# A decoder layer on one core: both score products of a pair on tiles of 32 rows, five pipeline stages, inputs laid out by feature

## The chip, the core and the metric

The kernel runs on one core of a Trainium2 chip. Its engines take their instructions from queues of their own and meet at semaphores: TensorE (PE; PEld is its weight load), VectorE (DVE), ScalarE (ACT), GpSimd (POOL) and SyncE (SP), which here issues all transfers. The metric is the time of one execution on the device in microseconds, as the median of several runs.

## The reference, cut to what matters

One decoder layer on 128 sequences of 64 tokens with 128 features, all in float32. D is the number of features, the layer has 16 heads of 8 features.

```python
x = layernorm(x + attention(x))             # causal softmax, 16 heads of 8
x = layernorm(x + retention(x, ctx))        # below
x = layernorm(x + experts(x))               # below

# retention: q from x, k and v from ctx; q and k turned by position (xpos)
sim  = (q @ k.T) * decay_mask               # per head, 64x64, no softmax
ret  = per_head_normalize(sim @ v)
gate = silu(x @ g_w.T + g_b)
y    = (ret * gate) @ out_w.T + out_b

# experts: 32 experts of 64 hidden units, the best 4 of each token
gates  = sigmoid(x @ expert_sel.T); all but the top 4 set to 0
hidden = relu(einsum('nd,edf->nef', x, keys)) * gates[:, :, None]
y      = einsum('nef,efv->nv', hidden, values)
```

## The kernel before

The 8192 tokens are worked in 16 tiles of 512 tokens, which are 8 sequences or four *pairs* of two. Each tile goes through four stages: self-attention (tile a of a turn), retention (t), the choice of experts with the end of retention (f), and the experts with the last norm (g). `over_tiles` (lines 204 to 216) runs all stages of neighbouring tiles in one turn: turn(i, i-1, i-2, i-3), three turns to fill the pipeline, a loop over 13 turns, three to empty it. The order of each engine's instructions is written out by hand in its own `turn`, and everything that crosses engines waits on a semaphore.

A turn has a *joint part* and then four pairs. In the joint part TensorE turns the inverse row sums (line 380), makes the output projection of attention (391), turns x and ctx from tokens by rows to features by rows (398, 402), and makes the projections q, k, v of tile a (408, 409, 424) and those of retention for tile t (414 to 447). For tile f it makes the variance (385), the output projection of retention (419), the turning of x2 (441) and the selection logits (455). VectorE finds the best four experts at the end of the joint part (801 to 816).

A pair p computes the attention scores of its two sequences: TensorE multiplies q with k_exp, in which GpSimd (`expand`, 886 to 890) has spread k over 8 heads, so that a product over 64 rows gives 8 heads at once (line 474; bank A[1] for the upper 64 rows, A[0] for the lower, four matmuls of 512 columns). In pairs 1 to 3 the second half waits until ScalarE has copied the last pair's result out of A[0] (line 471). VectorE adds the mask (828) and takes the row maximum (831), GpSimd subtracts it (910), ScalarE takes the exponential (641), TensorE transposes (510), ScalarE copies (651), TensorE multiplies with the values (`weighted_values`, 328 to 336), and ScalarE copies the result (663). In the same pair the similarities of retention of tile t are computed (line 499, eight matmuls of 256 columns, banks R[1] and R[0]), multiplied with the decay by VectorE (837), and multiplied with the values (519).

Between these, *blocks* of the experts fill TensorE's queue. There are 16 per tile, each of 128 hidden units: three products of 512 columns give the hidden units (`hidden_of`, 349 to 351, with x2 and the keys split in a high and a low part in f32r), VectorE applies relu and the gate (`gate_block`, 728), and one product of 512 columns in f32 (two instructions in the trace) adds the block's share to the sum (`from_experts`, 363). Block k's expert product comes behind the hidden products of block k+1. The table FILL (233 to 238) says where they stand: ten of a tile in the pairs of the turn in which the tile is f, six in the joint part of the next turn, where it is g.

The eight PSUM banks are A[0], A[1], R[0], R[1], M, two for the hidden units (HB), and Y for the expert sum. SyncE loads x and ctx in their token order, writes the chosen gates to memory and reads them back spread over the partitions, in four parts (GATE_PARTS).

## Time and profile before

| | us |
|---|---|
| median of 3 runs (1147.15 to 1148.31) | 1147.79 |
| the profiled execution | 1147.98 |
| its span, first to last instruction | 1146.2 |
| busy: TensorE, weight load | 1003.3 (88%), 579.3 (51%) |
| busy: VectorE, ScalarE, GpSimd | 737.9 (64%), 482.2 (42%), 465.0 (41%) |

The busy times are sums over the span, so they hide where an engine waits; the order of time shows it. In the rows below a line of the timeline has the start, the duration, the engine, the line of the code, the operation, its output and inputs with their shapes, and how many instructions are put together; what is in square brackets is the engine's idle time before it and what ended it. Matmuls overlap: the distance from start to start is what one costs in a full queue, and the duration is longer.

### The profile page before, as it was taken

The page shows a single profiled execution, that of the slowest core. Times are in us where ns is not written, and L with a number is a line of the kernel's source. Part 1 is how long each engine was busy: PE and PEld are TensorE (multiplying, and loading weights), DVE is VectorE, ACT ScalarE, POOL GpSimd, SP SyncE. Part 2 cuts the span into 40 slices and gives each one's busy share as a digit, 9 for nine tenths or more (in the row PEclk, how much of TensorE's full clock was granted, in tenths as well). Part 3 has the DMA queues.
Part 4 walks back from the last instruction along what each step waited for, and adds up shares of the span by engine and source line. Part 5 has one row for each costly group of instructions (what it writes and reads, how often), then busy time and mean ns, then how long its engine had stood idle before and what let it go on. Part 6 is the DMA issues. An engine that isn't in the chain of part 4 may idle for free.

```text
span 1146.2 us, 23646 instructions
## 1 busy us (share of the span) xinstructions
PE 1003.3 (88%) x8727; PEld 579.3 (51%) x8727; DVE 737.9 (64%) x1707; ACT 482.2 (42%) x1093; POOL 465.0 (41%) x342
## 2 busy tenths in 40 slices
PE   3676799898989999898989989898989989897966
PEld 2244456464555545464555545464555646453543
DVE  1446566867667676767667586776767586765532
ACT  2244534435363544444353544435353544534120
POOL 3335362716254262716345262616345262613100
PEclk9978899999999999999999999999999999999988
DMA  6000070704326070614316080623407080523452
GB/s 144 1 19 2 21 148 11 158 21 102 65 55 121 18 158 10 143 33 90 76 42 134 9 167 9 128 48 75 92 25 151 9 167 9 107 51 68 92 115 53
DMA packets 71404, 84.45 MB, mean 74 GB/s; under 512 B 9393, under 2 KB 37969, under 8 KB 71377
## 3 DMA queue, kind: packets, MB, share of 16 engines
q1 hardware_dynamic: 71376, 84.08, 34.9%
q8 instruction: 17, 0.28, 0.1%
q14 instruction: 11, 0.08, 0.0%
HBM read 78.83 MB, written 5.24 MB: 73 GB/s over the span
## 4 chain that ended last, share of the span: by engine, by line
PE 61%; DVE 9%; POOL 9%; issue 8%; ACT 7%; DMA 4%; SPq 1%; DVEq 0%; POOLq 0%; ACTq 0%
PE expert_sum L363 15%; PE hid L349 6%; PE attn L474 5%; POOL q_exp L890 4%; PE attn L510 4%; PE hid L351 4%; PE hid L350 4%; PE attn L333 3%; PE ret L499 3%; DMA gate_bc<-gate_rows 3%; PE ret L333 2%; DVE probs L828 2%; ACT x_tok L572 2%; POOL probs L910 2%; PE attn L319 2%
## 5 line engine op out<-in xcount | busy, mean ns | idle before, releaser
L363 PE MATMUL expert_sum<-hidden,vals_sb 128*128 128x512 f32 x512 | 268.2, 606 | 18.6 <-DVE hidden L728 18.5
L728 DVE SCALAR_TENSOR_TENSOR hidden<-hid,gate_bc 128x512 f32<-128x512 f32 x256 | 175.1, 684 | 118.0 <-PE hid L351 106.2
L890 POOL TENSOR_TENSOR k_exp<-kT,const 128x1024 f32<-128x1024 f32 x64 | 120.7, 1897 | 269.5 <-ACT kT L598 269.5
L910 POOL TENSOR_TENSOR probs<-probs,row_max 128x512 f32<-128x512 f32 x128 | 133.4, 1043 | 234.6 <-DVE row_max L831 234.6
L641 ACT ACTIVATE probs<-probs 128x512 f32<-128x512 f32 x128 | 80.7, 630 | 245.6 <-POOL probs L910 245.6
L349 PE MATMUL hid<-x2T_hi,keys_hi 128*128 128x512 f32 x256 | 143.1, 559 | 1.1 <-DVE h_tok L852 0.8
L828 DVE TENSOR_TENSOR probs<-attn,const 128x512 f32<-128x512 f32 x128 | 87.5, 683 | 81.8 <-PE attn L474 81.8
L890 POOL TENSOR_TENSOR q_exp<-q2T,const 128x1024 f32<-128x1024 f32 x64 | 120.7, 1896 | 8.4 <-PE ret L499 7.2
L363 PEld LDWEIGHTS expert_sum<-hidden,vals_sb 128*128 128x128 f32 x512 | 94.6, 190 | 51.9 <-DVE hidden L728 19.0
L510 PE MATMUL attn<-const,probs 128*128 128x128 f32 x512 | 76.6, 288 | 40.6 <-ACT probs L641 40.6
L510 PEld LDWEIGHTS attn<-const,probs 128*128 128x128 f32 x512 | 60.4, 146 | 88.3 <-ACT probs L641 66.2
L351 PE MATMUL hid<-x2T_hi,keys_lo 128*128 128x512 f32 x256 | 101.5, 397 | 0.0
L350 PE MATMUL hid<-x2T_lo,keys_hi 128*128 128x512 f32 x256 | 101.4, 396 | 0.0
L474 PE MATMUL attn<-k_exp,qT 64*64 64x512 f32 x512 | 92.6, 646 | 2.1 <-ACT v_pad L558 1.7
L831 DVE TENSOR_REDUCE row_max<-probs 128x8 f32<-128x512 f32 x128 | 87.8, 686 | 4.4
L837 DVE TENSOR_TENSOR simT<-ret,const 128x512 f32<-128x512 f32 x128 | 82.2, 684 | 7.0 <-PE ret L499 7.0
L846 DVE TENSOR_REDUCE row_sum<-probs 128x8 f32<-128x512 f32 x128 | 83.2, 678 | 5.0 <-ACT probs L641 4.5
L349 PEld LDWEIGHTS hid<-x2T_hi,keys_hi 128*128 128x128 f32 x256 | 48.6, 190 | 72.8 <-issue 64.2
L651 ACT ACTIVATE probsT<-attn 128x512 f32<-128x512 f32 x128 | 69.8, 591 | 33.3 <-PE attn L510 33.2
L499 PE MATMUL ret<-q_exp,k2T 64*64 64x256 f32 x1024 | 73.2, 392 | 1.1 <-POOL q_exp L890 1.1
L499 PEld LDWEIGHTS ret<-q_exp,k2T 64*64 64x64 f32 x1024 | 37.1, 133 | 46.2 <-issue 36.0
L333 PEld LDWEIGHTS attn<-probsT,v_pad 128*32 128x32 f32 x2048 | 34.2, 116 | 49.6 <-issue 34.4
(119 smaller groups left out, 1431.1 us busy)
## 6 DMA issues: line engine op xcount, KB each, us to landing
gate_bc<-gate_rows SPq DMA_DIRECT2D x32, 1024.0 KB, 16.2
gate_bc<-gate_rows SPq DMA_DIRECT2D x64, 256.0 KB, 4.6
gate_bc<-gate_rows SPq DMA_DIRECT2D x32, 512.0 KB, 8.3
x_tok<-in_x SPq DMA_DIRECT2D x16, 256.0 KB, 2.7
c_tok<-in_ctx SPq DMA_DIRECT2D x16, 256.0 KB, 2.8
out<-out_tok SPq DMA_DIRECT2D x16, 256.0 KB, 9.7
gate_rows<-gatesT SPq DMA_DIRECT2D x16, 64.0 KB
const<-in_consts SPq DMA_DIRECT2D x1, 549.0 KB, 3.8
```

Of the source, the lines that this page charges most:

```text
L333: last = mm(dst[32 * q:32 * q + 32, b * S:(b + 1) * S], v_pad[:, b, p * QUADS + q, 2 * e:2 * e + 2, :], weights(b, 2 * q + e), start=(e == ...
L349: mm(HB[k % 2][:, :], hi, x2T_hi[:, :], start=True, stop=False)
L350: mm(HB[k % 2][:, :], hi, x2T_lo[:, :], start=False, stop=False)
L351: mm(HB[k % 2][:, :], lo, x2T_hi[:, :], start=False, stop=True).then_inc(pe_hid, 1)
L363: mm(Y[:, :], vals_sb[:, k, :], hidden[k % 2][:, :], start=(k == 0), stop=(k == BLOCKS - 1)).then_inc(pe_y, 1)
L474: last = mm(A[half][b * S:(b + 1) * S, :], qT[rows, (2 * p + b) * S:(2 * p + b + 1) * S], k_exp[rows, p % 2, :, b * S:(b + 1) * S], start= ...
L499: last = mm(R[half][S * odd:S * odd + S, b * 4 * S:(b + 1) * 4 * S], k2T[rows, (2 * p + b) * S:(2 * p + b + 1) * S], q2_exp[rows, p % 2, o ...
L510: last = tr(A[half][:, c * P:(c + 1) * P], probs[half][:, c * P:(c + 1) * P], ident)
L728: v.scalar_tensor_tensor(out=hidden[k % 2][:, :], in0=HB[k % 2][:, :], scalar=0.0, in1=gate_bc[:, k, :], op0=ALU.max, op1=ALU.mult).then_i ...
L828: v.tensor_tensor(seqs(probs[half][:, :]), seqs(A[half][:, :]), over_seqs(causal), ALU.add).then_inc(masked, 1)
L890: gp.tensor_tensor(dst[:, p % 2, :, :], heads, pick, ALU.mult).then_inc(done, 1)
L910: gp.tensor_tensor(s, s, top, ALU.subtract).then_inc(shifted, 1)
```

## The change

The products of a pair are put together. `expand` spreads over 4 heads instead of 8, so that the attention scores become eight matmuls, on four groups of 32 rows (GROUPS) and two column halves, of 256 columns each. The similarities become eight of the same shape. The four banks of A and R become one tile B4; in each bank the scores take columns 0 to 255 and the similarities 256 to 511, and `bank_of` says which of a group's two halves goes to which bank. All of them are issued one after the other, with one semaphore (pe_pair) at the end of both. The two weighted products of a pair also follow each other and go into bank M, which the single steps that lie between the pairs use too.

The pipeline gets a fifth stage. Tile f now has only the end of retention and the choice of experts, and these stand among the pairs: the gated result at pair 0, the output projection and the second norm at pair 1, turned x2, logits and best four at pair 2, the gates' transpose and the gate projection of tile t at pair 3. The blocks belong to tile g, all 16 in one turn, four in the joint part and three in each pair. The last product, the turning of the sum and the last norm are stage e. The product with the gate moves from VectorE to GpSimd (ret_gate, gateT), ScalarE adds the bias (gsum), the inverse of the row sums is taken in three pieces.

The host lays inputs out by feature: x and ctx are loaded as xT and cT, the weights arrive turned. The turning on TensorE, the copies xT, cT and xr_tok on ScalarE and the turning of the weights at the start are gone; x in token order is loaded a turn later for the first norm.

```diff
-                heads = src[:, p * P:(p + 1) * P].rearrange("p (a t) -> p a t", a=1).broadcast_to([P, 8, P])
+                heads = src[:, p * P:(p + 1) * P].rearrange("p (a t) -> p a t", a=1).broadcast_to([P, 4, P])
...
+    def bank_of(r, c):
+        return 2 * (r // 2) + (r % 2 ^ c)
...
-        A = [ps("attn0"), ps("attn1")]
-        R = [ps("ret0"), ps("ret1")]
+        B4 = ps("four", [P, 4, TOK])
...
+        FILL = [("joint", "first", 1), ("joint", "values", 1), ("joint", "turned", 1), ("joint", "late", 1),
+                ("pair0", "one", 1), ("pair0", "two", 1), ("pair0", "three", 1),
+                ("pair1", "one", 1), ("pair1", "two", 1), ("pair1", "three", 1),
...
             def hidden_of(g, k):
                 if k == 0:
                     pe.wait_ge(x2T_split, 2 * g + 2)
...
+                after(pe, hid_set, 16 * g + k - 1)
...
                 def fill(part_, step):
+                    for k in blocks_at(part_, step):
+                        if g is not None:
+                            hidden_of(g, k)
+                        if k >= 1:
+                            if g is not None:
+                                from_experts(g, k - 1)
+                        elif e is not None:
+                            from_experts(e, BLOCKS - 1)
...
                 for p in range(PAIRS):
                     if a is not None:
...
+                        for c in range(2):
+                            for n in range(GROUPS):
+                                rows = slice(32 * n, 32 * n + 32)
+                                last = mm(B4[S * c:S * c + S, bank_of(n, c), 0:4 * S],
+                                          qT[rows, (2 * p + c) * S:(2 * p + c + 1) * S],
+                                          k_exp[rows, p, :, c * S:(c + 1) * S], start=True, stop=True)
...
+                        for c in range(2):
+                            for n in range(GROUPS):
+                                rows = slice(32 * n, 32 * n + 32)
+                                b = n % 2 ^ c
+                                last = mm(B4[S * c:S * c + S, bank_of(n, c), 4 * S:8 * S],
+                                          k2T[rows, (2 * p + b) * S:(2 * p + b + 1) * S],
+                                          q2_exp[rows, p, :, b * S:(b + 1) * S], start=True, stop=True)
+                    if r is not None:
+                        last.then_inc(pe_pair, 1)
+                    if f is not None and p == 1:
...
+                        last.then_inc(pe_out, 1)
+                    if f is not None and p == 2:
...
+                        turned(M, x2_tok).then_inc(pe_x2T, 1)
+                    fill(f"pair{p}", "one")
...
+                    fill(f"pair{p}", "two")
+                    if e is not None and p == 0:
...
+                            last = tr(M[:, c * P:(c + 1) * P], yT[:, c * P:(c + 1) * P], ident)
...
+                    if t is not None and p == 3:
+                        if f is not None:
+                            pe.wait_ge(gatesT_set, f + 1)
...
                         mm(M[:, :], wgT, x1T[:, :], start=True, stop=True).then_inc(pe_gate, 1)
...
+                                last = tr(B4[:, n, c * P:(c + 1) * P], probs[n][:, c * P:(c + 1) * P], ident)
                             last.then_inc(pe_probsT, 1)
+                    fill(f"pair{p}", "three")
...
+                            last = weighted_values(p, v2_pad, ret_weights, M[:, 0:P])
...
+                            last = weighted_values(p, v_pad, attn_weights, M[:, P:2 * P])
+                        last.then_inc(pe_rets, 1)
```

VectorE's order in a pair of the changed kernel (`DVE`), and what GpSimd has between two turns:

```diff
                 for p in range(PAIRS):
+                    if r is not None:
+                        dve.wait_ge(pe_pair, 4 * r + p + 1)
                     if a is not None:
+                        for n in range(2):
...
+                                            causal4, ALU.add).then_inc(masked, 1)
...
+                            v.tensor_reduce(row_max[:, n, :], seqs(probs[n][:, :]), axis=AX.X,
                                             op=ALU.max).then_inc(max_set, 1)
...
                     if t is not None:
+                        decayed_half(0)
+                    fill(f"pair{p}", "one")
+                    if t is not None:
+                        decayed_half(1)
+                    if f is not None and p == 0:
...
+                        v.tensor_tensor(gated[:, :], ret_gate[:, :], grs[:, :], ALU.mult).then_inc(gated_set, 1)
+                    if f is not None and p == 1:
...
+                        norm_stats(1, f)
...
+                    fill(f"pair{p}", "two")
+                    if e is not None and p == 0:
...
+                        norm_stats(2, e)
...
+                    if f is not None and p == 2:
+                        dve.wait_ge(sel_exp, f + 1)
...
                             v.tensor_reduce(row_sum[:, p, n, :], seqs(probs[n][:, :]), axis=AX.X,
                                             op=ALU.add).then_inc(sum_set, 1)
...
+                    fill(f"pair{p}", "three")
...
+            def turn(a, t, f, g, e):
+                if g is not None:
+                    pool.wait_ge(x2T_split, 2 * g + 1)
+                    gp.tensor_tensor(x2T_lo[:, :], x2T[:, :], x2T_hi[:, :].bitcast(f32),
+                                     ALU.subtract).then_inc(x2T_split, 1)
...
+                    if t is not None and p == 3:
+                        pool.wait_ge(gsum_set, t + 1)
+                        pool.wait_ge(sw_inv, t + 1)
+                        gp.tensor_tensor(gateT[:, :], gsum[:, :], sw[:, :], ALU.mult).then_inc(gate_set, 1)
```

ScalarE's order in a turn becomes: x2T_hi, kT, ret_sq, qT, yT, the first norm, x1T, the variance's root, the two value copies; then per pair the two exponentials, the copies of the steps that lie at this pair, the two copies of probsT, and at last the two results of the weighted products (rawT, ret_sep), at pair 3 followed by the last two passes of the gate (sw_inv).

## Rows read from the trace of the kernel before

**Rows 1.** Timeline of TensorE: the first instruction of turns 4 and 16.

```profile
245.06 0.60 PE L380 MATMUL attn<-const,inv_wide 128*128 128x128 f32 x4
...
1024.52 0.60 PE L380 MATMUL attn<-const,inv_wide 128*128 128x128 f32 x4
```

**Rows 2.** Busy time by stage of one turn: us, then each engine (instructions), clock, DMA, GB/s.

```profile
722.00:740.90 18.90, 15.73 (x183) 8.06 (x182) 16.94 (x47) 9.77 (x22) 13.81 (x11) 1.00 0.70 151
...
sum 64.96, PE 60.38 PEld 34.96 DVE 45.81 ACT 29.70 POOL 28.83; mean PE 20.13 PEld 11.65 DVE 15.27 ACT 9.90 POOL 9.61
```

**Rows 3.** Timeline: TensorE in pair 2, in which tile f has blocks.

```profile
743.30 1.63 PE L474 MATMUL attn<-k_exp,qT 64*64 64x512 f32 x8
...
744.86 0.50 PE L349 MATMUL hid<-x2T_hi,keys_hi 128*128 128x512 f32 x1
...
746.61 1.11 PE L499 MATMUL ret<-q_exp,k2T 64*64 64x256 f32 x16
...
747.65 0.50 PE L349 MATMUL hid<-x2T_hi,keys_hi 128*128 128x512 f32 x1
...
749.30 1.04 PE L510 MATMUL attn<-const,probs 128*128 128x128 f32 x8
...
750.27 0.65 PE L333 MATMUL ret<-simT,v_pad 128*32 128x64 f32 x32
...
753.19 1.63 PE L474 MATMUL attn<-k_exp,qT 64*64 64x512 f32 x8
```

**Rows 4.** Timeline: the other engines in the same pair.

```profile
744.42 0.69 DVE L828 TENSOR_TENSOR probs<-attn,const 128x512 f32<-128x512 f32 x1 [1.77 <-PE attn L474]
...
745.15 0.69 DVE L831 TENSOR_REDUCE row_max<-probs 128x8 f32<-128x512 f32 x1
...
745.91 1.04 POOL L910 TENSOR_TENSOR probs<-probs,row_max 128x512 f32<-128x512 f32 x1 [1.50 <-DVE row_max L831]
...
746.99 0.63 ACT L641 ACTIVATE probs<-probs 128x512 f32<-128x512 f32 x1 [3.28 <-POOL probs L910]
...
747.74 1.29 DVE L837 TENSOR_TENSOR simT<-ret,const 128x512 f32<-128x512 f32 x2
...
748.94 0.68 DVE L728 SCALAR_TENSOR_TENSOR hidden<-hid,gate_bc 128x512 f32<-128x512 f32 x1
```

**Rows 5.** Chain that ended last, joint part: start, us from step to step, what.

```profile
703.74 0.23 PE hid L349
...
705.29 0.44 PE attn L319 x4
...
709.44 0.86 PE ret L414 x2
...
710.30 0.89 PE ret L419 x8
```

**Rows 6.** Timeline of the joint part: VectorE's first norm and choice, ScalarE's norm.

```profile
703.77 0.69 DVE L758 TENSOR_TENSOR h_tok<-attn,xr_tok 128x512 f32<-128x512 f32 x1 [0.97 <-PE attn L391]
...
705.71 0.66 DVE L728 SCALAR_TENSOR_TENSOR hidden<-hid,gate_bc 128x512 f32<-128x512 f32 x1
...
707.22 1.64 ACT L572 ACTIVATE x_tok<-h_tok,shift,rstd 128x128 f32<-128x128 f32 x4
...
720.85 0.23 DVE L802 TENSOR_SCALAR sel_d<-sel_e 128x128 f32<-128x128 f32 x1 [1.32 <-ACT sel_e L616]
...
723.89 0.68 DVE L728 SCALAR_TENSOR_TENSOR hidden<-hid,gate_bc 128x512 f32<-128x512 f32 x1
```

**Rows 7.** Groups of instructions by line: busy us, mean ns of one, idle before.

```profile
L890 POOL TENSOR_TENSOR q_exp<-q2T,const 128x1024 f32<-128x1024 f32 x64 | 120.7, 1896 | 8.4 <-PE ret L499 7.2
...
L913 POOL TENSOR_TENSOR x2T_lo<-x2T,x2T_hi 128x512 fp32r<-128x512 f32 x16 | 20.3, 1271 | 38.1 <-ACT x2T_hi L636 38.1
```

**Rows 8.** Timeline: the first score product, and the last tile's gatesT.

```profile
22.69 1.98 PE L474 MATMUL attn<-k_exp,qT 64*64 64x512 f32 x8 [1.67 <-ACT v_pad L558]
...
1098.42 0.28 ACT L631 ACTIVATE gatesT<-hid 128x128 f32<-128x128 f32 x1 [4.23 <-PE hid L488]
```

More of the change, by code:

```diff
@@ L382, in turn @@
+                if a is not None:
+                    pe.wait_ge(kT_set, a + 1)
+                    token_values(xT, wvT, B4[:, 2, :]).then_inc(pe_v, 1)
                 if f is not None:
                     pe.wait_ge(sq_set, f + 1)
[L385 to L393 removed]
```

874 lines of the change are left out of this document (410 added, 464 removed), and 5 rows, old and new, of the table FILL.

## The prediction

> **What bounds the kernel now.** Every number is in microseconds. I read the page's busy times first, then TensorE's instructions in order of time to find the turns of the loop, then the busy time by stage, and last one pair on all engines. Between the first full turn and the last there are twelve equal periods, (1024.52 - 245.06) / 12 = 64.96 [rows 1]. In one of them TensorE is busy for 60.38 and VectorE for 45.81, at a granted clock of 1.00 (the level of 2.4 GHz); of the 4.6 that TensorE is idle, 3.2 lie in the stretch that holds pair 0 and the choice of experts [rows 2]. So the bound is TensorE's own queue, with a hole at the turn's middle. In a later pair the queue has no hole: 753.19 - 743.30 = 9.89 [rows 3], made of score product 1.56, block 1.75, similarity product 1.04, block 1.65, eight transposes 0.97, and two weighted products around one more block, 2.92 (so 1.17 for the two).
>
> Two things inside these 9.89 are overhead. The score product takes 1.56 although its eight matmuls of 512 columns are the same array work as the sixteen of 256 columns that take 1.04: its second half waits until ScalarE has copied bank A[0] (the wait at line 471). And a block costs 1.55 inside one tiling of the array, three products at 0.23 and an expert product at 0.86 [rows 5], but 1.75 between two products on smaller tiles [rows 3].
>
> **The products of a pair.** Sixteen instructions on four tiles take 1.04 from first start to the next product [rows 3]: four rounds of 0.215 (256 columns; 512 take 0.43, half of the 0.86 in rows 5) and 0.18 until the other tiling starts. The change issues 32 instructions of 256 columns on eight tiles of 32 rows by 64 columns. No row shows eight tiles at once. From below the cost is the same four rounds, 1.04; four at a time it is eight rounds, 1.90; two at a time sixteen rounds, 3.6. I take 1.07: in the similarity product two row halves and two column halves already run side by side without loss, so row tiles and column tiles both multiply. Against 1.56 + 1.04 that is 1.53 less. The three blocks then stand in one tiling (1.65 + 1.55 + 1.64, the last with its way out) and the two weighted products follow each other (1.04 instead of 1.17). TensorE's own work in a pair becomes 1.07 + 1.65 + 1.55 + 0.87 + 1.64 + 1.04 = 7.8, against 9.89.
>
> One rule speaks against this. The Trainium skill, TensorEngine Tiling, section "Gotcha 1: PSUM Pressure", says that row tiles write different PSUM banks and cannot use one bank at the same time; the change puts two row groups into each bank, in different halves of its partitions. By that rule the product takes the 1.90, which is the first rival below. No run here shows it: in rows 3 the two row halves write ret0 and ret1, a bank each.
>
> **But a pair does not become 7.8 long.** VectorE now waits for both products (pe_pair) and then does, before the gate of the pair's first block, two masks, two maxima and one decay. TensorE's expert product of that block, the second half of the fill "two", waits for this gate, and behind it in TensorE's queue stand the transposes, the third block, the weighted products and the next pair. A mask is followed by its maximum after 0.73, independent operations by each other after 0.60 (two in 1.20) [rows 4]. From the pair's start: products seen by VectorE at 1.13, masks and maxima 2 x (0.73 + 0.60), decay 0.60, gate 0.69, 0.1 to TensorE: 5.16. TensorE is there at 1.07 + 1.65 + 0.69 = 3.4 and waits 1.7. Then expert 0.86, transposes 0.87, block 1.64, weighted products 1.04: 9.57. The exponentials are no part of it: second maximum at 3.9, subtraction 1.04, exponential 0.63 [rows 4] end at 5.7, before the second half of the transposes.
>
> Now what is moved into the pairs. Pair 0: the four transposes of yT, 0.44 [rows 5], behind the wait: 10.0. Pair 1: the output product 0.89 lies ahead of the wait and is hidden by it; but VectorE does the sum and the statistics of the second norm, 1.94 (705.71 - 703.77, [rows 6]), and a shift ahead of the second gate, which comes at 8.5 instead of 6.3, and the third block waits for it: 10.55. Pair 2: the transposes and selection products (0.44 + 0.89) again fill the wait; the choice on VectorE, 723.89 - 720.85 = 3.04 [rows 6], follows the second gate and delays the next pair by 0.35: 9.57 here. Pair 3: with that delay, the gate projection (0.86) behind gatesT, which ScalarE copies after its second exponential: 10.75. Together 40.9. What is moved shares the one bank M with the weighted products, so each such step waits for ScalarE's two copies of the last pair (ret_set, raw_set), with the whole pair queued behind: they end some 0.7 after a pair's start, 0.95 in pair 2 where the norm's four passes stand ahead of them, and TensorE comes at 1.07, so I cost this at nothing; a later copy would cost its lateness only where the wait for the gate does not absorb it.
>
> **The joint part.** TensorE's work: seven 512-column products at 0.86, three products by tokens at 0.89, eight transposes 0.88 and four blocks at 1.55 [rows 5] give 15.8 (the turning of x and c, 0.88, is gone). Two waits are added. Block 0 needs x2T_lo, which GpSimd makes after the last turn's gateT. ScalarE first does two copies of 0.28 [rows 8] and three passes of 0.63 or a little more, to 2.7; GpSimd's gateT ends at 3.4 and x2T_lo 1.27 [rows 7] later, 4.75, where TensorE arrives at 3.1 with four fifths of the joint part queued behind: 1.65. At the end, the second query product is read at 16.15; VectorE 0.69, GpSimd's q2T 1.27 and the first expansion end at 19.2, and TensorE, done at 17.5, waits 1.7 with pair 0 behind it. An expansion has half the 1024 elements that take 1.90 [rows 7]; between 0.95 and 1.27 I take 1.0, nearest the half. The first norm stays hidden, barely: from sum to applied 707.22 + 1.64 - 703.77 = 5.1 [rows 6], so 7.2 + 0.1 + 5.1 = 12.4 where TensorE arrives at 12.2. I count 0.2 for it: joint part 19.4.
>
> **Sum.** One turn 19.4 + 40.9 = 60.3, 4.66 less than 64.96. VectorE's work stays near 45 (one product goes to GpSimd, gateT too, two small reciprocals come): hidden. GpSimd gets two passes of 1.27 and loses eight half expansions; ScalarE loses three copies and gets gsum: hidden. On SyncE's queue the stores and gate rows stand behind the loads of xT, cT and x; all have been released in the joint part or pair 2, before the gates of pair 3, and each gate part waits for the block that last read its place; blocks 8 to 15 are asked for at the end of pair 3 and needed some 25 later. If that cover failed it would show as VectorE waiting for gate_bc.
>
> Twelve turns: -55.9. Turns 0 to 3 end at 245.06 now. The first score product starts at 22.69 [rows 8]; without turned weights and x, and with the biases asked for sooner, I estimate 17: -5.6. Four pairs of one product each lose the half's wait of 0.5: -2; the inverse sums leave the place behind the splitting of the keys: -2. Turn 1 has the longer pair end: +2. Turn 2 gives its ten blocks away, of which I count 10 as gained. Turn 3 is a full one: -4.7. Together -22. At the end there is one turn more: from the start of turn 16 to gatesT of the last tile were 1098.42 - 1024.52 = 73.9 [rows 1, 8], now a turn without scores, 46, and a turn with blocks and the chain of the second norm, to its last pair 30.5: +2.6. After that the gate rows travel as before. 1146.2 - 55.9 - 22 + 2.6 = 1071, and 1.8 around the span (1147.98 - 1146.2) gives 1073; the median lies 0.2 below the profiled run, so 1072.
>
> **The rivals.** (1) Four tiles at a time, by the shared banks. Everything in a pair starts 0.86 later and the wait for the gate does not absorb it, since the gate is late by as much: 60 pairs x 0.86 + 8 single ones x 0.43 = 55, so 1127. For it: two row groups in one bank occur nowhere in this trace. Against it: they write different partitions. (2) Slower: tiles of 32 rows run only two at a time (two column halves of one row group). Then a pair costs 3.6 instead of 1.07: 60 x 2.5 + 8 x 1.3 = 160, so 1232. It decides from a product longer than 2.2, where the 75 won are spent (75 / 64 = 1.2 a pair). Against it: in rows 3 two row halves do run together. (3) The path through ScalarE and GpSimd in the joint part is longer than I have it (its three meetings have margins of 0.2 to 1.7), by as much as a turn wins: no change, 1148. (4) The waits vanish, and TensorE is the bound again with 15.8 + 4 x 7.8 + 3.6 of moved work = 50.7 a turn, so 12.5 turns x 9.6 less: 952. VectorE's order, with five operations ahead of the gate, speaks against it.
>
> **How the numbers follow.** Forecast 0.68; (1) 0.17; (2) 0.08; (3) 0.04; (4) 0.03. Below 1072 the range takes in masks and maxima at 0.60 throughout (1 a turn) and half of the joint waits (1.7 a turn), 12 x 2.7 = 32: 1040. Above it reaches to rival (1) with 3 to spare, 1130. What differs by 0.2% can't be told from no change here. Faster 0.88, the same 0.03, slower 0.09.
>
> **What would show it.** After the change the score and similarity matmuls should start within 1.07 of the block behind them (1.9 for rival 1, 3.6 for rival 2); pairs should stand 9.6 to 10.8 apart; the releaser of TensorE's idle time should be VectorE's hidden, some 1.7 in most pairs, and GpSimd's x2T_lo and q_exp once a turn; turns should be 60.3 apart at a clock of 1.00. I am wrong if TensorE is idle in other places, or if the turns are right and the first and last ones are not.

## The result and the profile after

| | before | after |
|---|---|---|
| median, us | 1147.47 (1146.31 to 1148.31, 4 runs) | 1131.85 (1127.74 to 1133.83, 4 runs) |
| the profiled execution, its span | 1147.98, 1146.2 | 1131.78, 1130.0 |
| ratio, 95% interval | | 0.986 (0.9831 to 0.9889) |

The change makes the kernel 1.4% faster, 15.6 where 75 were forecast. Forecast were 6.6% (1072), with 1130 as the upper end of the range; the median lies 1.85 beyond it. All times below are microseconds.

The page of the changed kernel: the span, the first two engines' busy time, TensorE's granted clock in 40 slices, and three groups of instructions with the idle time ahead of them.

```profile
span 1130.0 us, 24209 instructions
...
PE 903.5 (80%) x9104; PEld 555.3 (49%) x9104; DVE 741.5 (66%) x1706; ACT 459.6 (41%) x1059; POOL 402.2 (36%) x374
...
PEclk9967789999999999999999999999999999989899
...
L321 PE MATMUL expert_sum<-hidden,vals_sb 128*128 128x512 f32 x512 | 274.0, 617 | 81.0 <-DVE hidden L693 81.0
...
L313 PE MATMUL hid<-x2T_hi,keys_hi 128*128 128x512 f32 x256 | 151.5, 592 | 25.4 <-POOL x2T_lo L851 25.4
...
L404 PE MATMUL four<-k_exp,qT 32*64 32x256 f32 x1024 | 47.9, 432 | 32.1 <-POOL q_exp L845 30.3
```

TensorE's work fell by 100 (1003.3 to 903.5), its span by only 16: it now waits for VectorE's gate (81.0), x2T_lo (25.4) and q_exp (30.3), the three waits that were forecast.

The order of time of TensorE, at the start of pair 0 of one turn (start, duration, instruction, count, idle time before it and what ended it):

```profile
569.68 0.69 PE L404 MATMUL four<-k_exp,qT 32*64 32x256 f32 x16 [1.78 <-POOL q_exp L845]
570.16 0.65 PE L417 MATMUL four<-q_exp,k2T 32*64 32x256 f32 x16
570.74 0.50 PE L313 MATMUL hid<-x2T_hi,keys_hi 128*128 128x512 f32 x1
```

From the first score matmul to the block behind the products 570.74 - 569.68 = 1.06 pass, for both products on eight tiles, against 1.56 and 1.04 in [rows 3]. The forecast had 1.07.

Then the turns, by the first instruction of each (the inverse row sums): 231.14 for turn 4, 995.62 for turn 16, 764.5 for twelve turns, where 723.6 were forecast. The turns are not equal: eight of the twelve last 64.3 and four 62.6. This table has the stages of a full turn, from TensorE's first instruction of each, as most of the turns have them; "end" goes from the start of turn 16 to TensorE's last transpose of gates (the forecast's 76.5 counts to its copy, 0.3 later). The other rows are the experiments, which come in this order below; a label tells each.

| kernel | joint part | pair 0 | pair 1 | pair 2 | pair 3 | start of turn 4 | 12 turns | end | median |
|---|---|---|---|---|---|---|---|---|---|
| forecast | 19.4 | 10.0 | 10.55 | 9.57 | 10.75 | 223.1 | 723.6 | 76.2 | 1072 |
| the changed kernel | 20.4 | 10.25 | 10.46 | 9.72 | 13.4, 11.7 | 231.1 | 764.5 | 87.4 | 1131.85 |
| e1_pool_waits | 19.3 | 10.25 | 10.46 | 9.72 | 10.82 | 222.6 | 726.8 | 86.2 | 1084.15 |
| e5_x1b_only | 20.4 | 10.25 | 10.46 | 9.72 | 10.82 | 230.9 | 740.0 | 85.5 | 1106.08 |
| e2_filler2 | 20.4 | 10.25 | 10.46 | 9.72 | 11.72 | 230.5 | 751.0 | 85.7 | 1115.57 |
| e6_apart | 19.3 | 10.0 to 11.1 | 10.67 | 9.58 | 10.98 | 219.3 | 732.0 | 92.2 | 1092.01 |
| e7_gate_order | 19.3 | 9.65 | 10.49 | 9.12 | 11.31 | 225.1 | 719.0 | 84.9 | 1079.19 |
| e8_both | 19.3 | 9.23 | 10.49 | 9.59 | 10.55 | 221.2 | 710.6 | 89.5 | 1071.73 |
| e9_joint | 17.15 | 9.65 | 10.49 | 9.12 | 11.31 | 219.4 | 692.6 | 79.2 | 1041.03 |
| e10_sigmoid | 17.15 | 9.65 | 10.49 | 9.12 | 10.60 | 218.5 | 684.1 | 78.7 | 1031.58 |
| e11_p1 | 17.15 | 9.65 | 10.48 | 9.97 | 10.71 | 219.5 | 695.3 | 79.3 | 1042.14 |
| e12_root | 17.15 | 9.65 | 9.15 | 10.42 | 10.71 | 215.5 | 684.9 | 79.4 | 1028.33 |
| e14_sig_apart | 17.15 | 9.22 | 10.49 | 9.58 | 10.16 | 213.5 | 679.3 | 80.8 | 1023.25 |

Pairs 0 to 2 came as forecast, within 0.25. The misses of the span, 1130.0 against 1071, are 8.1 up to turn 4, 40.9 in the twelve turns, 11.2 at the end and -1.1 behind it. In a turn they are 1.0 in the joint part and 1.0 or 2.7 in pair 3; the other pairs add 0.3 net.

**The joint part and pair 2.** VectorE and GpSimd of the changed kernel around the first norm's shift and around the choice:

```profile
559.36 1.28 DVE L685 SCALAR_TENSOR_TENSOR shift<-moments,rstd 128x4 f32<-128x4 f32 x1
...
559.35 1.27 POOL L863 TENSOR_TENSOR k2T<-k2c,k2s 128x512 f32<-128x512 f32 x1 [2.49 <-DVE k2s L739]
...
596.66 1.13 DVE L800 TENSOR_SCALAR sel_d<-sel_e 128x128 f32<-128x128 f32 x1
...
596.43 1.27 POOL L892 TENSOR_TENSOR x1b_tok<-x_tok,ob 128x512 f32<-128x512 f32 x1
...
562.43 0.65 PE L278 MATMUL four<-const,x_tok 128*128 128x128 f32 x4 [0.90 <-ACT x_tok L546]
```

An operation on 4 elements a partition takes 1.28, and both of VectorE's end with GpSimd's or 0.1 behind it (559.35 + 1.27 = 560.62; 596.43 + 1.27 = 597.70). The choice's first step (sel_d), 0.23 in [rows 6], takes 1.13. Behind the late shift TensorE waits 0.90 for the norm's result (the last row). Over the whole execution:

```profile
L800 DVE TENSOR_SCALAR sel_d<-sel_e x16: 217/1130/1134, 154.3 to 1078.3; 128x128 f32<-128x128 f32 x16
```

(shortest, median and longest in ns). The trace of before held a milder case, a row that the prediction did not look for. The first row here is the shift on which its [rows 6] rests, the other two are a shift later in the same turn:

```profile
706.46 0.16 DVE L719 SCALAR_TENSOR_TENSOR shift<-moments,rstd 128x4 f32<-128x4 f32 x1
...
734.40 0.75 DVE L719 SCALAR_TENSOR_TENSOR shift<-moments,rstd 128x4 f32<-128x4 f32 x1
...
733.23 1.90 POOL L890 TENSOR_TENSOR k_exp<-kT,const 128x1024 f32<-128x1024 f32 x1
```

A shift takes 0.16 beside no GpSimd operation; at 734.40 it ends with GpSimd's k_exp, 733.23 + 1.90 = 735.13. VectorE's masks, decays and gates, which read one operand in PSUM, and its maxima keep their 0.68 beside GpSimd. A third operation that doesn't is the gated product at pair 0, which takes two operands from SBUF: 0.96 in most turns, 0.68 alone. No run here moves it.

```profile
575.44 0.96 DVE L778 TENSOR_TENSOR gated<-ret_gate,grs 128x512 f32<-128x512 f32 x1
```

The Trainium skill has this as a rule: in SBUF — State Buffer, section "Who interferes with whom", VectorE and GpSimd share a pair of SBUF ports, which is an exclusive lock. An operation of VectorE with two inputs in SBUF contends with one of GpSimd that reads SBUF; some with one input (`tensor_scalar` among them) can, and of these the page says "Whoever issues first gets the shared pair for the whole instruction". The traces agree with it: where GpSimd's operation starts first, 0.16 becomes 1.28 and 0.22 becomes 1.13.

**Pair 3.** TensorE in pair 3 of a long turn, in order of time:

```profile
602.51 1.12 PE L321 MATMUL expert_sum<-hidden,vals_sb 128*128 128x512 f32 x2 [0.39 <-DVE hidden L693]
603.48 0.27 PE L455 MATMUL third<-const,gates 128*128 128x128 f32 x1
...
606.35 1.55 PE L321 MATMUL expert_sum<-hidden,vals_sb 128*128 128x512 f32 x2 [1.90 <-DVE hidden L693]
607.69 1.91 PE L471 MATMUL third<-x1T,wT 128*128 128x512 f32 x2
609.40 1.50 PE L479 MATMUL four<-const,probs 128*128 128x128 f32 x8
```

And the busy time of the engines in three stretches of the same pair; the granted clock is the number behind the five engines:

```profile
603.50:606.90 3.40, 1.50 (x7) 0.77 (x5) 3.37 (x7) 1.28 (x3) 2.09 (x2) 1.00 0.00 0
606.90:610.30 3.40, 3.40 (x9) 1.76 (x8) 2.88 (x6) 0.81 (x3) 0.00 (x0) 0.50 0.07 19
610.30:613.50 3.20, 3.18 (x74) 2.13 (x72) 0.69 (x1) 2.10 (x5) 0.00 (x0) 1.00 0.76 173
```

TensorE waits 0.39 and 1.90 for VectorE, then the clock is at 0.50, its lower level of 1.2 GHz: the gate projection takes 1.91 instead of 1.02. This is in eight of the twelve turns, and is the 1.7 between the long and the short ones. What decides in which turns it falls, the trace doesn't tell: the other four have the same waits in pair 3, and pair 0 has waits of 1.78 (above) and 1.74 and keeps 1.00 in all twelve.

```profile
574.98 1.12 PE L321 MATMUL expert_sum<-hidden,vals_sb 128*128 128x512 f32 x2 [1.74 <-DVE hidden L693]
```

In the kernel before the granted clock was 1.00 from 149 to 1057.

### The profile page after: what moved, and what is told of

Same layout as the page of the kernel before. It is cut to its first block, busy times and chain, and to the rows that moved or that the text cites. A ratio compares the mean times of both kernels' runs of the same rounds, so it can differ in the third digit from the quotient of the medians.

```text
span 1130.0 us, 24209 instructions
## 1 busy us (share of the span) xinstructions
PE 903.5 (80%) x9104; PEld 555.3 (49%) x9104; DVE 741.5 (66%) x1706; ACT 459.6 (41%) x1059; POOL 402.2 (36%) x374
## 4 chain that ended last, share of the span: by engine, by line
PE 39%; DVE 33%; issue 9%; ACT 7%; POOL 6%; DMA 3%; DVEq 1%; SPq 1%; POOLq 0%; ACTq 0%
PE expert_sum L321 10%; DVE probs L759 8%; DVE hidden L693 5%; PE third L291 5%; DVE simT L767 5%; PE four L479 3%; PE four L404 3%; ACT x_tok L546 2%; PE four L417 2%; DVE stats L676 2%; PE hid L313 2%; DVE row_max L763 2%; DVE shift L685 2%; PE third L471 2%; POOL q2T L865 2%
## 5 line engine op out<-in xcount | busy, mean ns | idle before, releaser
L313 PE MATMUL hid<-x2T_hi,keys_hi 128*128 128x512 f32 x256 | 151.5, 592 | 25.4 <-POOL x2T_lo L851 25.4
L759 DVE TENSOR_TENSOR probs<-four,const 128x512 f32<-128x512 f32 x128 | 87.7, 685 | 112.9 <-PE four L417 92.3
L479 PE MATMUL four<-const,probs 128*128 128x128 f32 x512 | 84.3, 313 | 35.5 <-DVE simT L767 19.8
L479 PEld LDWEIGHTS four<-const,probs 128*128 128x128 f32 x512 | 70.6, 163 | 74.5 <-ACT probs L597 28.9
L767 DVE TENSOR_TENSOR simT<-four,const 128x512 f32<-128x512 f32 x128 | 86.5, 681 | 4.6 <-PE four L417 4.6
L616 ACT ACTIVATE probsT<-four 128x512 f32<-128x512 f32 x128 | 70.4, 594 | 36.1 <-PE four L479 36.0
L845 POOL TENSOR_TENSOR k_exp<-kT,const 128x512 f32<-128x512 f32 x64 | 73.2, 1154 | 17.4 <-ACT kT L560 17.4
L404 PE MATMUL four<-k_exp,qT 32*64 32x256 f32 x1024 | 47.9, 432 | 32.1 <-POOL q_exp L845 30.3
L898 POOL TENSOR_TENSOR gateT<-gsum,sw 128x512 f32<-128x512 f32 x16 | 20.4, 1276 | 145.1 <-ACT sw L641 145.1
L845 POOL TENSOR_TENSOR q_exp<-q2T,const 128x512 f32<-128x512 f32 x64 | 66.6, 1041 | 5.6 <-DVE h_tok L793 4.4
L546 ACT ACTIVATE x_tok<-h_tok,shift,rstd 128x128 f32<-128x128 f32 x128 | 52.6, 485 | 24.5 <-DVE shift L685 24.5
L314 PEld LDWEIGHTS hid<-x2T_lo,keys_hi 128*128 128x128 f32 x256 | 49.8, 195 | 20.2 <-issue 20.2
## 6 DMA issues: line engine op xcount, KB each, us to landing
xT<-in_x_T SPq DMA_DIRECT2D x16, 256.0 KB, 10.6
```

The costliest lines, as they stand in the source:

```text
L313: mm(HB[k % 2][:, :], hi, x2T_hi[:, :], start=True, stop=False)
L314: mm(HB[k % 2][:, :], hi, x2T_lo[:, :], start=False, stop=False)
L479: last = tr(B4[:, n, c * P:(c + 1) * P], probs[n][:, c * P:(c + 1) * P], ident)
L759: v.tensor_tensor(probs[n][:, :].rearrange("p (a b t) -> p a b t", a=2, t=S), B4[:, 2 * n:2 * n + 2, 0:4 * S].rearrange("p a (b t) -> p a ...
L767: v.tensor_tensor(simT[n][:, :, :], B4[:, 2 * n:2 * n + 2, 4 * S:8 * S], decay[:, 2 * n:2 * n + 2, :], ALU.mult).then_inc(decayed, 1)
L845: gp.tensor_tensor(dst[:, p, :, :], heads, pick, ALU.mult).then_inc(done, 1)
```

## The experiments

Theory A: the shift and sel_d, small operations of VectorE on SBUF, stand still beside GpSimd's (0.9 in the joint part, about 0.9 in pair 3, as pair 2's choice ends late). Theory B: the clock falls because TensorE has stood idle in pair 3. Theory C takes the forecast's own account of a pair further: a pair is as long as VectorE's way from the products to the gate, so that joining the products gains nothing by itself.

**e1_pool_waits: GpSimd starts those two operations later.**

```diff
+                    pool.wait_ge(sh_set[0], t + 1)
                     gp.tensor_tensor(k2T[:, :], k2c[:, :], k2s[:, :], ALU.add)
...
                             pool.wait_ge(h_set[1], f + 1)
+                            pool.wait_ge(sel_add, f + 1)
                         gp.tensor_tensor(x1b_tok[:, :, :], ...
```

> GpSimd's sum that makes k2T waits until VectorE's first shift is done, and its x1b waits until VectorE's choice has its sel_add; no work is added or left out. Theory A (VectorE's operations that read and write SBUF alone stand still while GpSimd runs a two-input operation): the shift takes 0.2 instead of 1.28, sel_d 0.22 instead of 1.13, the joint part falls from 20.4 to 19.5 and pair 3 from 13.4 by 0.8, 1.7 a turn, so 1132 becomes 1105 to 1112; if the shorter wait in pair 3 also spares the clock its drop, another 1.1 a turn, about 1095. Rival (the overlap is a coincidence): the two operations keep their 1.2, or shrink with no change of the turn, 1130 to 1136.

Measured: 1084.15, ratio 0.9441 (0.9423 to 0.946). The same places in its trace, and pair 3's wait:

```profile
535.61 0.16 DVE L685 SCALAR_TENSOR_TENSOR shift<-moments,rstd 128x4 f32<-128x4 f32 x1
...
535.91 1.27 POOL L864 TENSOR_TENSOR k2T<-k2c,k2s 128x512 f32<-128x512 f32 x1 [2.81 <-DVE shift L685]
...
571.79 0.22 DVE L800 TENSOR_SCALAR sel_d<-sel_e 128x128 f32<-128x128 f32 x1
...
572.23 1.28 POOL L894 TENSOR_TENSOR x1b_tok<-x_tok,ob 128x512 f32<-128x512 f32 x1 [0.63 <-DVE sel_d L800]
...
580.57 1.13 PE L321 MATMUL expert_sum<-hidden,vals_sb 128*128 128x512 f32 x2 [1.65 <-DVE hidden L693]
581.53 1.02 PE L471 MATMUL third<-x1T,wT 128*128 128x512 f32 x2
```

The shift and sel_d have their own length, the joint part is 1.1 shorter, pair 3 10.82, and every full turn 60.57 (forecast: 60.3). Two waits, with no work removed, give 47.7. Theory A stands for the two operations; as put on record, for all that read and write SBUF alone, it is too wide, since VectorE's maxima (0.69) and its reciprocal in the choice (0.95) take the same beside GpSimd as alone. The gain is more than the 20 to 27 expected of the waits alone, and more than the 37 with the clock's drop spared (1095): 37.7 lie in the twelve turns, 8.6 up to turn 4, the rest behind. The clock no longer falls in pair 3, which fits B but doesn't prove it.

**e5_x1b_only** has the second wait alone.

> Only the second of the two waits: GpSimd's x1b after VectorE's sel_add; k2T is as in the changed kernel. Theory A: sel_d takes 0.22, pair 3 is 10.8 in every full turn and the clock does not fall in it, while the shift keeps 1.28 and the joint part 20.4; a turn is 61.7, 24 less over twelve turns, 1101 to 1106 in all, and the first wait is the rest, 18 to 22. Rival (the joint part's longer wait is what lets the clock fall in pair 3): some pairs 3 still last 12.5 and the clock still falls, 1112 to 1122.

Measured: 1106.08. The joint part keeps 20.4, pair 3 is 10.82 in every turn and the clock doesn't fall in it. So 25.8 hang on one 0.9 in pair 2, nearly all (24.5) in the twelve turns and with the clock's part in it, and 21.9 on the shift; of these 13.2 are in the twelve turns, and 8.3 lie up to turn 4, where the clock differs from kernel to kernel.

**e2_filler2: B alone.** GpSimd is left as it was, TensorE gets work that nobody reads, in pair 3 where it stood idle.

```diff
                             pe.wait_ge(raw_set, 4 * a + 3)
+                        if t is not None and a is not None:
+                            for _ in range(2):
+                                mm(M[:, :], wgT, x1T[:, :], start=True, stop=True)
                         pe.wait_ge(gates_set, f + 1)
```

> The changed kernel with two extra products of 512 columns into bank M in pair 3, ahead of the wait for the choice and of the transpose that writes M anew (1.7 of work that nobody reads, where TensorE stood idle 1.9 before the gate); GpSimd's order stays as changed, so VectorE's gate comes as late as before. Theory B (the clock halves in two of three turns because TensorE has stood idle in pair 3): all full turns are 62.6 apart, no half-clock stretch between turn 4 and turn 15, 1.1 a turn less, about 1118. Rival (the fall has another cause, or the work in the gap lengthens the pair): turns of 62.6 and 64.3 mixed as before, or all longer, 1131 to 1150.

Measured: 1115.57, with 1.7 more of TensorE's work in each turn. Its pair 3:

```profile
597.75 1.88 PE L456 MATMUL third<-x1T,wT 128*128 128x512 f32 x4
...
600.62 1.12 PE L321 MATMUL expert_sum<-hidden,vals_sb 128*128 128x512 f32 x2 [0.19 <-DVE hidden L696]
601.58 1.02 PE L474 MATMUL third<-x1T,wT 128*128 128x512 f32 x2
```

The gate comes as late as before, the wait is 0.19, the gate projection takes 1.02, and all turns are 62.6. Theory B stands for pair 3: with VectorE's operations as late as before, filling TensorE's idle time is enough to keep the clock. Four half-clock stretches remain, at the start of pair 0 of every third turn, ahead of the wait for VectorE's gate, which takes them up; these turns are no longer, but "none" was expected. As 751.0 shows, 13.5 of the twelve turns' 37.7 in e1 were the clock's.

**e6_apart: the joint step undone**, on e1. Scores, block one, similarities; VectorE's masks start on the scores alone, and TensorE writes the similarities when the masks have read their banks. (No run has masks that read the scores while the similarities are still being written into the same banks.)

```diff
                                           k_exp[rows, p, :, c * S:(c + 1) * S], start=True, stop=True)
+                        last.then_inc(pe_sc, 1)
...
                     fill(f"pair{p}", "one")
+                    if t is not None:
+                        if a is not None:
+                            pe.wait_ge(masked, 8 * a + 2 * p + 2)
+                        for c in range(2):
+                            for n in range(GROUPS):
...
-                        dve.wait_ge(pe_pair, 4 * r + p + 1)
...
+                        dve.wait_ge(pe_sc, 4 * a + p + 1)
                         for n in range(2):
                             i = 8 * a + 2 * p + n
...
+                        dve.wait_ge(pe_pair, 4 * t + p + 1)
                         decayed_half(0)
```

> On the kernel with both GpSimd waits (1084): the joint step is undone. Scores, the block that followed both, then the similarities, on the same tiles of 32 rows; the scores give a semaphore of their own, VectorE's masks start on it, TensorE writes the similarities after the masks have read their banks, and the first decay waits for the similarities. Theory C (a pair is as long as VectorE's way to the gate, counted from the products; the joining is worth nothing while TensorE waits for that gate): masks 0.48 earlier, every pair 0.4 to 0.5 shorter, 1.6 to 2.0 a turn, 1057 to 1064. Rival (the joining is what gains, or the exponentials set the pair): the pair stays 9.7 or becomes 0.3 to 0.5 longer, 1084 to 1115.

Measured: 1092.01, 7.9 more than e1: within the rival's bounds, but not by its mechanism, for the pairs are 9.58 and 10.67 where they were 9.72 and 10.46. Theory C falls as stated: pair 1 and pair 3 became longer, not shorter. In pair 2 TensorE has no wait left in e6: its own work there, with the steps moved in and 0.45 for a second product, is now the bound. In pair 0 it has one more wait, for the masks:

```profile
545.84 0.69 PE L442 MATMUL four<-q_exp,k2T 32*64 32x256 f32 x16 [0.52 <-DVE probs L762]
```

and there the clock falls in six of the twelve turns (pair 0 then lasts 10.6 to 11.1). The twelve turns are 5.2 longer, the end 6.0, and turn 4 starts 3.3 earlier. The 5.2 are the clock's: a turn of e6 in which it doesn't fall lasts 60.58, one of e1 60.57.

Theory D in its place: a pair is as long as the later of two sums, TensorE's own work (7.8 and what is moved in) and VectorE's way.

**e7_gate_order:** on e1, products joined, VectorE's gate of block one ahead of the first decay.

```diff
-                    if t is not None:
-                        decayed_half(0)
                     fill(f"pair{p}", "one")
                     if t is not None:
+                        decayed_half(0)
                         decayed_half(1)
```

> On the kernel with both GpSimd waits (1084), both products in one step: VectorE does the gate of the pair's first block ahead of the first decay instead of behind it; no work is added or left out. Theory C: the gate comes 0.6 earlier and the transposes then wait for the exponentials of the second half (second maximum, subtraction 1.04, exponential 0.63), which end 0.5 to 0.7 before TensorE gets there now, so each pair is 0.4 to 0.6 shorter, 2 a turn, 1055 to 1066. Rival (the exponentials, or the first decay that the transposes also wait for, already set the pair): 1080 to 1088.

Measured: 1079.19, 5 less than e1 where 18 to 29 were expected (7.8 less in the twelve turns, but turn 4 starts 2.5 later). Pair 2 falls by the 0.6 to 9.12 and has no wait on TensorE; that is its own work, 7.8 + 0.44 + 0.89 = 9.13 by the forecast's terms. Pair 0 gains 0.6 too. But pair 1 stays, and pair 3 loses 0.5: it starts earlier, and VectorE is still at pair 2's choice and sums.

**e8_both:** e6 and e7 together.

> The joint step undone, as in the earlier run on that, and VectorE's gate of the first block ahead of the first decay: to be held against the kernel with this gate order and both products in one step (1079, pair 2 at 9.12, which has no wait left in it). Theory D (a pair is as long as the later of two sums, TensorE's own work and VectorE's way): in pair 2 TensorE's own work is 0.45 more when the products stand apart, so pair 2 becomes 9.5 to 9.6; pairs 1 and 3, where VectorE's way is the longer, gain 0 to 0.4 from the earlier masks; 1078 to 1092. Rival (joining is worth nothing where it is set by TensorE either): pair 2 stays 9.1 to 9.2 and the whole is 1060 to 1075.

Measured: 1071.73, 7.5 less than e7 (8.4 in the twelve turns, 3.9 up to turn 4, and the end is 4.6 longer). The time is below D's 1078 and in the rival's range, yet pair 2 is 9.59, as D says and the rival doesn't: pairs 0 and 3 are 0.42 and 0.76 shorter by the earlier masks, more than I had allowed for them. **e14_sig_apart** makes the same edit on e10 below.

> The kernel with the sigmoid on ScalarE (1031.6), with the two products of a pair apart (scores, block, similarities, each with its own semaphore): the same edit that gave 7.5 on the kernel at 1079. If what the joining costs is the masks' later start in the pairs that VectorE sets, pairs 0 and 3 are 0.3 to 0.6 shorter and pair 2 0.47 longer, 0.2 to 0.6 a turn, 1022 to 1029. Rival (by now TensorE's own work sets the pairs, and joining pays): 1032 to 1040.

Measured: 1023.25, 8.3 less: pairs 0 and 3 shorter by 0.43 and 0.44, pair 2 longer by 0.46, which is 4.9 in the twelve turns; 5.0 more lie up to turn 4, and the end is 2.2 longer. So the joining has no fixed worth here: it saves TensorE 0.46 in a pair, which pays where TensorE's own work sets the pair (pair 2), and starts VectorE's masks 0.48 later, which costs where VectorE sets it. With the gate behind the decay (e6) a full turn at full clock is as long either way, and the 7.9 for the joining are the clock and the end; with the gate ahead of the decay a full turn is 0.7 (e8) or 0.4 (e14) shorter with the products apart.

**e9_joint: the joint part's two waits**, on e7.

```diff
                     run(x2T_hi[:, :], x2T[:, :], ACT.Copy).then_inc(x2T_split, 1)
+                if f is not None:
+                    act.wait_ge(sw_exp, f + 1)
+                    run(sw[:, :], sw[:, :], ACT.Ln, bias=one).then_inc(sw_log, 1)
...
                                      ALU.subtract).then_inc(x2T_split, 1)
+                if f is not None:
+                    pool.wait_ge(gsum_set, f + 1)
...
-                    gp.tensor_tensor(q2T[:, :], q2c[:, :], q2s[:, :], ALU.add).then_inc(q2_set, 1)
...
+                    v.tensor_tensor(q2T[:, :], q2c[:, :], q2s[:, :], ALU.add).then_inc(q2_set, 1)
```

The same lines of the gate leave the end of the turn, where they stood for tile t.

> On the kernel with both GpSimd waits and the gate ahead of the decay (1079), two moves in the joint part, no work added: ScalarE's copy x2T_hi and GpSimd's x2T_lo go ahead of the gate's logarithm, exponential and product, and the sum q2T goes from GpSimd (1.27) to VectorE (0.69). If the two waits of TensorE in the joint part are what the trace says (1.29 for x2T_lo, 1.78 for q_exp), the joint part falls from 19.3 to 17.3 to 17.6, 1.7 to 1.9 in each of some 15 turns, 1050 to 1054. Rival (what is pushed back, k_exp, the gated product and k2T, or the first norm, becomes the late one): 1062 to 1080.

Measured: 1041.03, 38.2 less than e7 and below the 1050 expected. The wait for x2T_lo is gone from the full turns, that for q_exp is

```profile
525.16 0.69 PE L404 MATMUL four<-k_exp,qT 32*64 32x256 f32 x16 [1.15 <-POOL q_exp L847]
```

and the joint part 17.15. In the full turns nothing that was pushed back became late. 26.4 of the 38.2 lie in the twelve turns, 5.8 up to turn 4, and the end is 5.7 shorter: turns 16 and 17 wait 0.99 and 2.26 for x2T_lo where e7 waits 3.02 and 4.29.

**e10_sigmoid:** on e9, ScalarE makes the choice's sigmoid in place of VectorE's sum and reciprocal.

```diff
-                        v.tensor_scalar(sel_d[:, :, :], sel_e[:, :, :], 1.0, None, ALU.add).then_inc(sel_add, 1)
-                        v.reciprocal(sel_g[:, :, 0:E], sel_d[:, :, :]).then_inc(sel_inv, 1)
...
+                        run(sel_d[:, :, :], sel_e[:, :, :], ACT.Ln, bias=one).then_inc(sel_add, 1)
+                        run(sel_g[:, :, 0:E], sel_d[:, :, :], ACT.Exp, scale=-1.0).then_inc(sel_inv, 1)
```

> On the kernel with the two moves in the joint part: the choice's sigmoid leaves VectorE (sum 0.22 and reciprocal 0.95 in pair 2) and becomes a logarithm and an exponential on ScalarE; GpSimd's x1b waits for the end of the choice. Theory D: pair 3 starts with VectorE still at work on pair 2 (choice, sums, gate), so pair 3 shortens by what leaves VectorE, 11.3 to 10.1 to 10.5, about 1 a turn, 13 to 18 in all against the kernel without it. Rival (gatesT and the gate projection set pair 3): within 4 of it.

Measured: 1031.58, 9.4 less than e9, where 13 to 18 were expected: pair 3 falls by 0.71 only. Of the 1.17 that left VectorE, 0.52 came back as a wait for ScalarE's result (the first row below). VectorE then still has the sums and a gate of pair 2 to do when pair 3 starts (TensorE at 550.05):

```profile
547.80 0.47 DVE L809 MAX8 tops<-sel_g 128x8 f32<-128x32 f32 x4 [0.52 <-ACT sel_g L615]
...
549.51 1.27 DVE L822 TENSOR_REDUCE row_sum<-probs 128x8 f32<-128x512 f32 x2
550.70 0.68 DVE L699 SCALAR_TENSOR_TENSOR hidden<-hid,gate_bc 128x512 f32<-128x512 f32 x1
551.30 0.68 DVE L768 TENSOR_TENSOR probs<-four,const 128x512 f32<-128x512 f32 x1
```

**e11_p1** and **e12_root:** pair 1, which no edit so far had moved. In e11, on e10, VectorE does the second gate ahead of the second norm, and TensorE turns x2 a block later; e12 besides moves ScalarE's root of that norm behind its two copies of probsT. The first lines of the diff are VectorE's (e11 and e12), the last ScalarE's (e12 alone).

```diff
+                    if p == 1:
+                        fill(f"pair{p}", "two")
                     if f is not None and p == 1:
                         dve.wait_ge(pe_out, f + 1)
...
-                    if f is not None and p == 1:
-                        root(1, f)
                     if f is not None and p == 2:
...
                     if f is not None and p == 1:
+                        root(1, f)
                         if g is not None:
```

> On the kernel with the sigmoid on ScalarE: in pair 1 VectorE does the gate of the second block ahead of the second norm's sum and statistics, and in pair 2 TensorE turns x2 behind the first block and takes the selection products behind the second. Theory D: in pair 1 the third block's wait of 1.06 for that gate goes, pair 1 falls from 10.5 to 9.4 to 9.8, pair 2 grows by at most 0.4: 0.4 to 1.0 a turn, 6 to 15 less. Rival (the norm's chain, now later, takes it back in pair 2 or pair 3): no change or up to 10 more.

> The kernel in which VectorE's second gate of pair 1 goes ahead of the second norm (1042, pair 1 unchanged at 10.48), and besides ScalarE does that norm's logarithm and exponential behind its two copies of the turned probabilities in pair 1, not ahead of them. Theory E (with VectorE's gate out of the way, pair 1 was held by ScalarE, which stood 2.1 waiting for the statistics with those copies queued behind): TensorE's wait of 1.11 for probsT goes, pair 1 becomes 9.3 to 9.6, pair 2 stays within 0.4 of 9.97, 0.6 to 1.2 a turn, 1024 to 1034. Rival (the norm's chain sets pairs 1 and 2 together): the sum of both stays 20.4, 1039 to 1045.

Measured: e11 1042.14, 10.6 more than e10 where 6 to 15 less were expected; pair 1 unmoved, pair 2 0.85 longer. Its pair 1 on ScalarE and TensorE:

```profile
544.38 0.30 ACT L538 ACTIVATE var_ln<-moments,const 128x4 f32<-128x4 f32 x1 [2.14 <-DVE moments L686]
...
544.82 1.06 ACT L627 ACTIVATE probsT<-four 128x512 f32<-128x512 f32 x2
...
545.94 0.65 PE L291 MATMUL third<-probsT,v_pad 128*32 128x64 f32 x32 [1.11 <-ACT probsT L627]
```

ScalarE stood 2.14 waiting for the norm's statistics with the copies of probsT behind it. With the root behind them (e12) pair 1 falls to 9.15, but pair 2 grows to 10.42: both together 19.57, as in e10 (19.61). So theory E holds for pair 1, whose wait for probsT is gone; the sum of both fell by 0.88 from e11's 20.45, against its rival, but only to what it was in e10. Of the 3.3 that e12 has less than e10 none lies in the full turns, and 3.0 lie up to turn 4.

The best version measured is e14, 1023.25, ratio 0.8922 (0.8907 to 0.8937).

## Why the prediction was wrong

**What held.** The product's 1.06 (forecast 1.07), so that rivals 1 (1.90) and 2 (3.6) are out. By the rule named there (the Trainium skill, TensorEngine Tiling, Gotcha 1) the product would have taken 1.90; the trace doesn't agree: two row groups wrote one bank, in different halves of its partitions, side by side. Pairs 0 to 2, within 0.25, and by the mechanism: the wait for the gate is 1.74 in pair 0 (1.7 forecast) and ends 5.30 behind the pair's start (5.16 forecast, from terms that add up to 5.18), and it is 0.36 in pair 2, where the moved steps were to fill it. The waits for x2T_lo (1.65 forecast, 1.29 measured) and q_exp (1.7; 1.78); gate rows and loads hidden in the full turns. Rival 3 had the mark of the joint part, but its size was 1.0 and not 4.7; rival 4 didn't occur.

**What failed** is the pricing of VectorE's small steps: each duration was taken from a row of the old order, and what GpSimd does beside that step in the new order stands in no term. "From sum to applied 5.1" in the joint part and "the choice on VectorE 3.04" both come from [rows 6], with a shift of 0.16 and a sel_d of 0.23; in the changed order k2T falls beside the shift and x1b beside sel_d, and they take 1.28 and 1.13. The first norm, in the joint part, counted at 0.2 for being just late, was the place to look. The overlap cost 1.1 a turn there (shown by e1 against e5) and 0.9 in pair 3 (e5 against the short turns of the changed kernel, 11.7 to 10.8). With a wait on GpSimd's side for each of the two (e1), 47.7 of the 59 by which the span missed are gone, the clock's part among them.

**The clock** was taken as 1.00 for every turn, as [rows 2] shows it in a stretch in which TensorE is idle for 3.2. In pair 3 it fell, behind waits that GpSimd's overlap had lengthened (0.39 and 1.90; 1.65 in e1): 1.7 in two of three turns (shown by e2). In the mean of the twelve turns that is 1.1, and with the 2.0 of the overlap 3.1 of the 3.4 by which a turn missed; e1's turn, 60.57, is 0.27 over the forecast. Of the 8.1 up to turn 4 about half is turn 1: it was to be 2 longer than before and is 6.1 longer (56.7 against 50.7), at a granted clock of 0.75 where before it had 0.84; turns 2 and 3 gained 8.0 and 2.1 where 10 and 4.7 were forecast. The 8.1 is gone in e1 (222.6), but not in e5 (230.9). Turns 1 and 2 run at a granted clock of 0.75 and 0.81 in the changed kernel and 0.75 and 0.78 in e1, and the start of turn 4 differs by up to 17.7 from kernel to kernel; its cause stays open.

**The end** was mis-sized by 11.2: a turn without scores was put at 46, without its working, and took 51.9; the turn behind it, put at 30.5 up to its last pair, took 35.8. TensorE's waits in the joint part of turn 16 of the changed kernel, and at the start of turn 17:

```profile
1000.15 0.80 PE L313 MATMUL hid<-x2T_hi,keys_hi 128*128 128x512 f32 x1 [3.02 <-POOL x2T_lo L851]
...
1006.50 1.02 PE L372 MATMUL third<-ret_sq,const 128*128 128x512 f32 x2
...
1011.01 0.66 PE L278 MATMUL four<-const,x_tok 128*128 128x128 f32 x4 [1.04 <-ACT x_tok L546]
...
1018.26 0.69 PE L417 MATMUL four<-q_exp,k2T 32*64 32x256 f32 x16 [1.79 <-POOL q_exp L845]
...
1051.83 0.80 PE L313 MATMUL hid<-x2T_hi,keys_hi 128*128 128x512 f32 x1 [4.30 <-POOL x2T_lo L851]
...
1054.97 1.91 PE L372 MATMUL third<-ret_sq,const 128*128 128x512 f32 x2
```

With less work ahead of them the same chains through ScalarE and GpSimd cost more there, not less. Around both waits for x2T_lo the clock is at its lower level too; the first two rows are stretches like those of pair 3 above, the last three the same place in a full turn:

```profile
999.40:1006.40 7.00, 6.25 (x15) 4.16 (x16) 1.80 (x5) 0.60 (x1) 1.94 (x2) 0.51 1.05 205
1050.60:1057.60 7.00, 5.77 (x10) 3.25 (x11) 0.69 (x1) 1.27 (x2) 2.41 (x2) 0.51 1.05 222
...
618.04 0.49 PE L313 MATMUL hid<-x2T_hi,keys_hi 128*128 128x512 f32 x1 [1.29 <-POOL x2T_lo L851]
...
619.68 1.05 PE L359 MATMUL third<-wT,attnT 128*128 128x128 f32 x8
...
621.44 1.05 PE L283 MATMUL four<-wT,xT 128*128 128x128 f32 x8
```

Block 0 and the two products behind it take 1006.50 - 1000.15 = 6.35 in turn 16, and 621.44 - 618.04 = 3.40 in the full turn; block 0 alone takes 3.14 in turn 17, and 1.64 in the full turn. So some 4.4 of the end's 11.2 are the clock's, an estimate from these rows. e9 takes 5.7 of the end back. The rest was not taken apart by a run.

**The range** ended at rival 1's time. It was built from costs of TensorE's side and of its waits; neither the overlap of VectorE with GpSimd nor the clock had a bound in it. That the median lies so near its end is chance, since rival 1, which sets that end, did not occur.

## What to carry to other kernels

When steps are moved, write down for each small operation what will run beside it on GpSimd, not only what is queued ahead of it: an operation of 0.16 with both inputs in SBUF took as long as a whole GpSimd instruction here, and a wait on GpSimd's side, which had time, mended it. Price a term at each end of the pipeline, where there is less work to cover a wait, from rows of its own. Price a wait of TensorE by more than its length if it may bring the clock down. Joining two steps under one semaphore saves the engine that issues them, and delays the one that waits for the first; which counts differs from pair to pair.

## What the runs showed of the hardware

VectorE's `scalar_tensor_tensor` on 128x4 took 0.16 alone and 1.28 beside GpSimd's 128x512 sum; `tensor_scalar` on 128x128 0.22 and 1.13; `tensor_tensor` on 128x512 with both inputs in SBUF (the gated product) 0.68 and 0.96. GpSimd's own 1.27 did not change beside the first two. Eight tiles of 32 rows by 64 columns ran 32 instructions of 256 columns in 1.06, two row groups to a bank. In pair 3 the clock went to half after waits of 0.39 and 1.90, in eight of twelve turns, and not once there after a wait of 1.65 (e1), or of 0.38 and 0.19 with work between them (e2). In pair 0 of the same kernel it stayed at 1.00 with waits of 1.78 and 1.74.
